# Experts: half of an expert's second product moves over the border of two search turns, and its rows are turned from the fourth pass on

**Profile.** One profiled execution on the slowest core, in us unless ns is written; L12 is line 12 of the kernel. 1 busy time (PEld: TensorE's weight loads), 2 busy tenths in 40 slices (PEclk: granted clock), 3 DMA queues, 4 the chain that ended last, 5 costly groups with the idle time before them and its releaser, 6 DMA issues. The chain is left out here.

```text
span 1671.5 us, 34586 instructions
## 1 busy us (share of the span) xinstructions
PE 1204.8 (72%) x10990; PEld 792.5 (47%) x10990; DVE 1032.4 (62%) x2742; ACT 696.9 (42%) x1450; POOL 778.5 (47%) x744
## 2 busy tenths in 40 slices
PE   1899999999999693676767705379969367677780
PEld 0344444444444391455556604369969045555660
DVE  4566666667666538987774054825554898777402
ACT  0666666676766435111221406355543512112140
POOL 1577777777778500144446710045520014444671
PEclk9999999999999855687777957779995568877795
DMA  5000000000000030011111140000003001111117
GB/s 135 2 1 0 0 0 0 0 0 0 0 0 1 9 104 18 14 40 41 39 41 54 54 109 10 0 10 0 0 1 101 29 14 40 40 41 41 53 54 210
DMA packets 68115, 54.50 MB, mean 33 GB/s; under 512 B 13008, under 2 KB 57424, under 8 KB 68048
## 3 DMA queue, kind: packets, MB, share of 16 engines
q1 hardware_dynamic: 51536, 32.70, 6.9%
q0 software_dynamic: 8192, 16.79, 3.2%
q10 hardware_dynamic: 8320, 4.19, 0.8%
HBM read 32.69 MB, written 20.97 MB: 32 GB/s over the span
## 5 line engine op out<-in xcount | busy, mean ns | idle before, releaser
L318 POOL TENSOR_TENSOR patt_aa<-patt_aa,causal_aa 128x512 f32<-128x512 f32 x256 | 319.4, 1275 | 100.6 <-DVE patt_aa L442 100.6
L442 DVE TENSOR_TENSOR patt_aa<-p_second_aa,first_aa 128x512 f32<-128x512 f32 x384 | 247.4, 686 | 163.1 <-ACT first_aa L375 161.4
L1178 POOL DMA_INDIRECT rows_e<-norm_rows,index_e x128 | 126.7, 990 | 441.5 <-DVE index_e L924 400.1
L375 ACT ACTIVATE first_aa<-p_first_aa 128x512 f32<-128x512 f32 x384 | 208.5, 596 | 146.3 <-PE p_first_aa L533 142.5
L533 PE MATMUL p_first_aa<-q_t_aa,k_t_aa 32*128 32x512 f32 x768 | 217.3, 642 | 30.5 <-ACT first_aa L375 30.5
L533 PE MATMUL p_second_aa<-q_t_aa,k_t_aa 32*128 32x512 f32 x768 | 233.9, 642 | 0.0
L1096 PE MATMUL p_cnt_e<-reach_e,ones_e 128*128 128x240 bf16 x448 | 102.9, 334 | 163.4 <-DVE reach_e L962 152.9
L1193 POOL DMA_INDIRECT ffn_rows<-yb_e,index_e x128 | 132.0, 1031 | 58.1 <-issue 38.9
L1034 PE MATMUL p_h_e<-rows_t_e,w_e 128*128 128x512 f32 x256 | 150.6, 720 | 0.4 <-ACT hid_e L1144 0.3
L1096 PEld LDWEIGHTS p_cnt_e<-reach_e,ones_e 128*128 128x128 bf16 x448 | 32.5, 107 | 226.8 <-DVE reach_e L962 197.2
L552 PEld LDWEIGHTS p_z_aa<-patt_aa,v_aa 128*32 128x32 f32 x3072 | 74.7, 109 | 124.0 <-issue 68.3
(11 more groups left out here) (213 smaller groups left out, 2342.9 us busy)
## 6 DMA issues: line engine op xcount, KB each, us to landing
norm_rows<-norm_n SPq DMA_DIRECT2D x32, 256.0 KB, 2.3
w_e<-L_ffn_w SPq DMA_DIRECT2D x32, 256.0 KB
buf_r<-ffn_rows SPq DMA_DIRECT2D x16, 512.0 KB, 6.2
out<-x ACTq DMA_DIRECT2D x8, 512.0 KB, 8.5
rows_e<-norm_rows,index_e POOLq DMA_INDIRECT x128
ffn_rows<-yb_e,index_e POOLq DMA_INDIRECT x128
b_e<-L_ffn_b SPq DMA_DIRECT2D x16, 64.0 KB
lanes<-c_lanes SPq DMA_DIRECT2D x1, 256.0 KB, 3.1
```

The source lines that it names most:

```text
L318: pool.tensor_tensor(patt[n % LAG][:, b, :, :], patt[n % LAG][:, b, :, :], causal[:, None, :].broadcast_to([P, 4, P]), ALU.mult).then_inc( ...
L375: act.activation(first[n % 2][:, b, :], p_first[b][:], ACT.Identity).then_inc(first_copied, 1)
L442: dve.tensor_tensor(patt[n % LAG][:, b, :, :].rearrange("p h q -> p (h q)"), p_second[(2 * n + b) % ROOMS][:], first[n % 2][:, b, :], ALU. ...
L1178: pool.indirect_dma_start(rows[lpar][:, j, :], None, norm_rows, bass.IndirectOffsetOnAxis(ap=list_of(l, lpar)[:, j:j + 1], axis=0)).then_i ...
```

**Starting point.**

| | before |
|---|---|
| median of 3 runs | 1677.01 us |
| profiled execution | 1673.28 us, span 1671.5 us |
| PE busy | 1204.8 us (72%) |
| VectorE busy | 1032.4 us (62%) |
| ScalarE busy | 696.9 us (42%) |
| GpSimd busy | 778.5 us (47%) |
| mean granted TensorE clock | 0.826 |
| turn 6 of the first experts' phase | 837.48 to 878.35 us, 40.87 us |
| turn 2 of it (no network in the turn before) | 685.14 to 718.32 us, 33.18 us |

**Task.**

```python
def balanced_assignment(scores):            # 8192 tokens, 8 experts, 1024 tokens each
    for e in range(E):
        s = jnp.where(taken, -jnp.inf, scores[:, e])
        _, idx = jax.lax.top_k(s, C)
        parts.append(idx)
        taken = taken.at[idx].set(True)
    return jnp.concatenate(parts)

norm = layer_norm(feat, ln_g, ln_b)
sort_by_expert = balanced_assignment(norm @ centroids.T)
routed = feat[sort_by_expert].reshape(E, C, D)
h = layer_norm(routed, ln_g, ln_b)
h = jax.nn.gelu(jnp.einsum('ecd,edf->ecf', h, w1) + b1[:, None, :])   # 128 -> 512
h = jnp.einsum('ecf,efd->ecd', h, w2) + b2[:, None, :]                # 512 -> 128
out = routed + h                            # back in the tokens' order
```

**Change tried.** Each network is cut after its down product 3. The first four down products now stand where the last four stood (around the marks, in the lists' entries 8 and 9), and the last four come in passes 0 and 1 of the next turn. Turning the rows moves from passes 1 and 2 to passes 3 and 4, and the up products move with it, to passes 4 to 7. ScalarE copies the second half of the result, and GpSimd scatters it, in the next turn too. In the turns without a search the order of the pieces is the same with the four late down products first.

```diff
-                        pieces = [[], [lambda: turn_rows(0)], [lambda: turn_rows(1), lambda: up(0), lambda: up(1)],
+                        pieces = [[], [], [], [lambda: turn_rows(0)], [lambda: turn_rows(1), lambda: up(0), lambda: up(1)],
                                   [lambda: up(2), lambda: up(3)], [lambda: up(4), lambda: up(5)],
                                   [lambda: up(6), lambda: up(7)], [lambda: down(0), lambda: down(1)],
-                                  [lambda: down(2), lambda: down(3)], [lambda: down(4), lambda: down(5)],
-                                  [lambda: down(6), lambda: down(7)]]
+                                  [lambda: down(2), lambda: down(3)]]
+                    if rest:
+                        pieces[0] = [lambda: down(4, c - 1, 1 - par), lambda: down(5, c - 1, 1 - par)]
+                        pieces[1] = [lambda: down(6, c - 1, 1 - par), lambda: down(7, c - 1, 1 - par)]
+                    if isinstance(e, int) and e == E + 1:
+                        pieces.append([lambda t=t: down(t) for t in range(4, 8)])
                     if not seek:
                         for n, piece in enumerate(sum(pieces, [])):
-                            if lists and n == 3:
+                            if lists and n == 4:
                                 for q in range(CHUNKS):
                                     list_chunk(E - 2, q)
...
+                    if later:                     
+                        copy_y(1, c - 1)
                     copy_rows(0)
                     copy_rows(1)
                     for m in range(8):
                         gelu(m)
-                    copy_y(0)
-                    copy_y(1)
+                    copy_y(0, c)
+                    if isinstance(e, int) and e == E + 1:
+                        copy_y(1, c)
...
+                    if compute and (not isinstance(e, int) or e > 2):
+                        scatter(e - 3, 1 - par, half, 1)
                     if lists:
                         gather(lists[0], 1 - par, half - 1 + par)
                     for l in lists[1:]:
                         gather(l, par, half)
                     if compute:
-                        scatter(e - 2, par, half)
+                        scatter(e - 2, par, half, 0)
+                    if isinstance(e, int) and e == E + 1:
+                        scatter(e - 2, par, half, 1)
```

More of the change, by code:

```diff
@@ L1015, in turn @@
                     c = e - 2
+                    rest = compute and (not isinstance(e, int) or c > 0)
                     def turn_rows(h):
@@ L1035, in up, with down @@
                                   start=True, stop=True).then_inc(up_done, 1)
-                    def down(t):
+                    def down(t, c=c, par=par):
                         pe.wait_ge(gelu_done, 8 * c + (4 if t < 4 else 8))
-                        if t % 4 == 0 and (not isinstance(e, int) or c > 0):
+                        if t % 4 == 0 and (not isinstance(c, int) or c > 0):
                             pe.wait_ge(y_copied, 2 * c - 1 + t // 4)
@@ L1145, in gelu, with copy_y @@
                                        bias=b1[par][:, f:f + 1]).then_inc(gelu_done, 1)
-                    def copy_y(h):
+                    def copy_y(h, c):
                         act.wait_ge(down_done, 2 * c + h + 1)
-                        if later:
+                        if not isinstance(c, int) or c > 0:
                             act.wait_ge(y_ready, 2 * c + h - 1)
@@ L1179, in gather, with scatter @@
                                                 bass.IndirectOffsetOnAxis(ap=list_of(l, lpar)[:, j:j + 1], axis=0)).then_inc(gathered[lpar], 16)
[L1181 to L1194, removed]
+                def scatter(c, par, half, h):
+                    if h == 0:
+                        pool.wait_ge(wl[par], 64 * half)
+                        if isinstance(c, int) and c == E - 1:
+                            pool.wait_ge(scattered[par], 16 * SLOTS * (half - 1))
+                    part = slice(h * SLOTS // 2, (h + 1) * SLOTS // 2)
+                    pool.wait_ge(y_copied, 2 * c + h + 1)
+                    pool.tensor_tensor(yb[par][:, part, :], y[:, part, :], b2[par][:, None, :].broadcast_to([P, SLOTS // 2, D]),
+                                       ALU.add).then_inc(y_ready, 1)
+                    wait_apart(pool, y_ready, 2 * c + h + 1, wait_passed)
+                    for j in range(part.start, part.stop):
+                        pool.indirect_dma_start(ffn_rows, bass.IndirectOffsetOnAxis(ap=list_of(c, par)[:, j:j + 1], axis=0),
+                                                yb[par][:, j, :], None).then_inc(scattered[par], 16)
                 def turn(e, par, half):
                     _, lists, compute = does(e)
+                    if compute and (not isinstance(e, int) or e > 2):
+                        scatter(e - 3, 1 - par, half, 1)
                     if lists:
```

**Outcome.** Run time went up by 0.53%.

The changed kernel takes 1684.10 us (median of 10 runs, 1681.61 to 1686.35); the kernel before took 1674.43 us in the 10 runs beside it. The ratio is 1.0053, with an interval of 1.0042 to 1.0065 (it isn't the quotient of the two medians, which lie 9.7 us or 0.58% apart): the changed kernel is slower.

What follows compares the result with a forecast made beforehand. The prediction took a searching turn as bound by its chain of passes between VectorE and TensorE; 0 to 5 us lost in search against 4 to 7 won in the tail gave 1674 us, range 1657 to 1691.

Steps and rivals of the forecast that it cites:

- the gain in the tail: Turns 7 to 9, after the last search: the tail gains 2 to 3.5 us a phase, 4 to 7 in both.
- GpSimd's idle 3.56 us before the last gather: Tail: the last list's matmuls come ahead of the down products, so this idle time should mostly go.
- The late down products: Turn 7: the late down products fill a wait for gathered rows; part of the tail's 2 to 3.5 us a phase.
- The rival: Follow-up theory B: dividing the network costs the tail; with both places back, tail 105 us or more, time 1681 to 1686.
- 0 to 0.6 us lost per turn: Searching turns: the summed loss per turn, 0 to 5 us over both phases.
- 0.6 won: Searching turn: turning rows and up products leave passes 1 and 2, so pass 3 may come about 0.6 us sooner.
- 0.9 lost: Pass 4: second turning, an up pair and two list pieces take about 4.7 us against 3.75, 0.9 us lost.
- up to 1 lost: Passes 0 and 1: late down pairs, 2.0 us each, mostly fit the gaps; half clock costs up to another microsecond.
- pass 0: Searching turn's dear place: counts behind four down products, TensorE some 5 to 6 us late; no gain expected.

**Why the prediction was wrong.**

I forecast 1674 us, a little faster, with the gain in the tail: the turns 7 to 9, which no longer search. Measured were 1684.1 us, slower by a ratio of 1.0053. The time lay in the range, on the other side of the kernel before.

**The main cause.** The change divides each expert's network and puts four late down products first in turn 7, the turn behind the last search, but two things that turn places by a piece's number, the ranking of the last expert's tokens and the last list's matmuls, kept their numbers and so slid four pieces forward. TensorE then stands 5.64 us at the ranking, waiting for the index of the list before, with six up products still behind it, and the last list goes ahead of the down products. Expert 6's first half is copied 9 us later (942.60 against 933.64 us), which uses up the 5.86 us by which it used to be early, and GpSimd, whose additions and scatters run on to the end of the phase, waits 3.61 and 2.00 us. The tail grew by 7.3 and 7.0 us in the two phases. It was shown from both sides: with both places put back behind their old pieces the changed kernel took 0.9991 of the time before (0.9982 to 1.0001), no measurable difference, and the undivided kernel with the new places alone took 1.0064 (1.0046 to 1.0082), as much as the change's whole loss. The list's place weighs more: with it alone put back the kernel took 1.0021 of the time before, with the ranking's alone 1.0047; only both together bring all of it back.

**The step that failed: the tail.** The prediction took the list's earlier place as a gain: GpSimd's idle 3.56 us before the last gather should mostly go, and GpSimd would run on to the phase's end, 2 to 3.5 us a phase won. The idle time measured 3.82 us, and the tail was 7.3 and 7.0 us longer. TensorE reached the list's matmuls at 909.72 us, later than the 907.99 of before, because the ranking ahead of them waits for an index that VectorE makes at 901.50, once GpSimd's scatters are through; before, the index came at 901.13, while TensorE still had up products to do. I had looked at what the list waits for, and not at the ranking's own wait; and I took GpSimd for the only limit of the tail, while TensorE had no more than 5.86 us in hand. The Trainium skill, "PSUM — Partial Sum Buffer", section "Engine vs sequencer instructions", says that matmuls start and complete in program order. The trace agrees: no up product was started in the 5.64 us of the ranking's wait.

The late down products did fill the wait for gathered rows, as I had said: before, TensorE stood 6.34 us ahead of turning expert 5's rows (886.45). But the turning began at 889.53, 3.1 us later, as the list of expert 6 had also come to stand ahead of it. That place was changed along in every divided kernel and not tried by itself; the change's whole loss appears without it, and with it kept nothing measurable is lost.

**The rival was wrong in the main, with a share.** The rival was that dividing the network itself costs the tail, since half of a second product now lies behind the last search. It explains most of what was left when both places were put back: the tail was then 103.62 and 102.89 us, where the kernel before had 99.84 and 99.41 in its own trace. In every divided kernel, and in neither undivided one, GpSimd's addition of expert 4's first half waits 2.0 to 2.6 us for ScalarE: the four down products it needs stand around the marks of the last search, not ahead of them. The first gather of turn 7 follows 25.4 to 26.9 us behind the mark that ends the last search in the three divided kernels with one or both places put back, and 24.3 and 24.1 us in the undivided one with the new places, on the same chip. So the division costs the head of the tail some 1.2 to 2.8 us a phase by these traces; in the change itself it was 1.6 of the 7.3 us (25.34 against 23.79 us). It doesn't simply add to the places' cost: in the undivided kernel with the new places GpSimd's waits for experts 6 and 7 were 4.55 and 2.00 us, the whole loss by themselves.

**The search: small as said, with the other sign.** I summed 0 to 0.6 us lost per turn, though the terms I named (0.6 won, 0.9 lost, up to 1 lost) add up to 0.3 to 1.3; the search became 2.8 and 3.2 us shorter a phase. Expected at pass 0 was no gain, as four other down products of the same size stand there: in turn 6 it went from 8.22 to 7.46 us, from `s` to its count, but in the four later runs it took 8.2 to 8.4 us, divided or not. Expected in the pass with the second turning, an up pair and two list pieces was 0.9 us lost; measured at the count behind it were 1.35 (3.74 to 5.09 us). What I left out was pass 2, which fell from 5.61 to 3.79 us: before the change a VectorE operation of 0.23 us took 2.05 us there, until GpSimd's addition ended, and now 0.70. That gain isn't steady. With both places back, pass 2 of the same turn took 5.10 us: another VectorE operation, of 0.69 us elsewhere, met GpSimd's addition there and took 1.99. That the addition is what holds VectorE up was read from the traces and not tried. With both places back the search was 1.4 and 2.6 us shorter than in the undivided kernel traced on the same chip; that and the division's own cost at the head of the tail leave no difference, so the division alone is worth nothing that these runs can measure.

**What to carry to other kernels.**

When pieces are put ahead of a list whose neighbours are placed by position, every position number behind them has to be read again: an order that nobody meant to change may have changed with them. Before an earlier place is booked as a gain, ask what the moved instruction itself waits for, and which pieces on its engine now stand behind that wait. And an engine that paces the end is only the limit as long as its suppliers keep ahead: read how many microseconds they are early before adding to their work.

**What the hardware showed that I had not expected.**

Beside GpSimd's gathers TensorE showed gaps that no semaphore in the trace explains. The last list's 64 matmuls took 4.06 us between two gathers, at a granted clock of 1.00 (the changed kernel with only the list put back), but from 913.76 to 921.86 us, 8.1 us, most of it beside a gather and at a clock of 0.70, in the kernel with both places back. All transfers together moved only some 48 GB/s (905 to 915 us in the kernel before). Beside the gathers around the marks of turn 5, ScalarE and VectorE went on 4.9 and 5.9 us behind the modelled ends of TensorE's work (844.26 against 839.41 us, 845.70 against 839.81). What holds TensorE up there wasn't tried.

The granted clock was 0.51, near the lower of the two levels (1.2 of 2.4 GHz), from 914.80 to 919.90 us in the changed kernel, where about 24 of the 64 records of down products were done in 5.10 us; from 919.90 to 924.60 it was 1.00, and the other 40 or so were done in 4.70. Ahead of the fall TensorE had gaps in its list matmuls (busy 4.27 of the 5.12 us before). With only the list put back, 32 such records ahead of it took 3.73 us and 32 behind it 3.82, at 1.00. So the down products behind the list cost more in the changed kernel by the lower clock, too.
